# Moving small VectorE work in a three-block attention layer: maxima split, normalisation, class products, value bias

## The edit

The row maxima are kept as f32; the first part is read as the upper half of each word (a bf16 view with a stride), so that a split is two subtractions in place of two casts and two subtractions. The layer norm's last step goes from VectorE to GpSimd. The products of queries with g are 16 further columns of the query weight, made once on GpSimd; VectorE copies 32 numbers in place of two products and a sum. The value bias is multiplied by the output weight once and added to the output bias, and ScalarE copies the cross units' values, as it does the other units'.

```diff
-                t.append(("turn_bias", 0))
+                t += [("turn_bias", 0), ("value_bias", 0)]
...
-        nm = sb("nm", [P, 2, NM])
-        nmr = sb("nmr", [P, NM])
-        mp = sb("mp", [P, 2, 3 * NM], BF16)
+        nm = sb("nm", [P, 2, 3 * NM])
...
+        def upper(g, a, b):
+
+            return nm[:, g % 2, :].bitcast(BF16).rearrange("p (m two) -> p m two", two=2)[:, a:b, 1]
...
-            m, rest_m = nm[:, g % 2, 0:n], nmr[:, 0:n]
-            k = mp[:, g % 2, 0:3 * n].rearrange("p (k m) -> p k m", k=3)
             eng.wait_ge(max_taken, chunk_base[g] + len(max_chunks(g)))
             if half_no[g] >= 2:
                 eng.wait_ge(filled, turn("max_rows", live_halves[half_no[g] - 2]) + 1)
-            link(eng.tensor_copy(k[:, 0], m))
-            if half_no[g] > 0:
-                eng.wait_ge(max_parts, half_no[g])
-            link(eng.tensor_tensor(rest_m, m, k[:, 0], ALU.subtract))
-            link(eng.tensor_copy(k[:, 1], rest_m))
-            eng.tensor_tensor(k[:, 2], rest_m, k[:, 1], ALU.subtract).then_inc(max_parts, 1)
+            k0, k1, k2 = (nm[:, g % 2, n * k:n * (k + 1)] for k in range(3))
+            link(eng.tensor_tensor(k1, k0, upper(g, 0, n), ALU.subtract))
+            eng.tensor_tensor(k2, k1, upper(g, n, 2 * n), ALU.subtract).then_inc(max_parts, 1)
...
-                    for dst, a in ((v_bias[:, :], rows(L0_xattn_bv)), (o_bias[:, 0, :], rows(L0_xattn_bo)),
+                    sp.dma_start(v_col[:, :], L0_xattn_bv.rearrange("(d a) -> d a", a=1)).then_inc(small_in, 16)
+                    for dst, a in ((o_bias[:, 0, :], rows(L0_xattn_bo)),
...
-                    n = 3 * maxima(g)
-                    last = pe.transpose(bench16[0:n, 0:P], mp[:, g % 2, 0:n], identb[:, :])
+                    n = maxima(g)
+                    last = pe.transpose(bench16[0:3 * n, 0:P], upper(g, 0, 3 * n), identb[:, :])
...
+                elif task == "value_bias":
+                    pe.wait_ge(w_in, 16 * 6)
+                    pe.wait_ge(small_in, 16 * 8)
+                    last = pe.matmul(bench[:, 0:D], v_col[:, 0:1].broadcast_to([P, P]), w[:, 1, O, :],
+                                     start=True, stop=True)
...
+                    if UNITS[u][1] == 0:
+                        pe.wait_ge(dir_ready, 1)
                     wait_cleared(pe, "turn_x3", u)
                     for t in range(NT):
-                        last = pe.matmul(bench[:, P * t:P * (t + 1)], xt3[:, UNITS[u][1], P * t:P * (t + 1)],
-                                         w[:, 2, Q, :], start=True, stop=True)
+                        last = pe.matmul(bench[:, S * t:S * t + D + NH], xt3[:, UNITS[u][1], P * t:P * (t + 1)],
+                                         wq_dir[:, :], start=True, stop=True)
...
-                    act.activation(sq[:, :], bench[:, 0:S], ACT.Square).then_inc(sq_ready, 1)
-                elif task == "values" and kind(u) != CROSS:
+                    act.activation(sq[:, :].rearrange("p (t d) -> p t d", t=NT),
+                                   bench.rearrange("p (t c) -> p t c", t=NT)[:, :, 0:D], ACT.Square).then_inc(sq_ready, 1)
+                elif task == "values":
...
-                    dve.wait_ge(max_parts, half_no[g] - 1)
+                    dve.wait_ge(filled, turn("max_rows", live_halves[half_no[g] - 2]) + 1)
...
+                    if i > 0:
+                        dve.wait_ge(xn_ready, i)
...
-                else:
-                    dve.wait_ge(rstd_ready, i + 1)
-                    if i > 0:
-                        before = [k for k in norm_order if norm_order[k] == i - 1][0]
-                        task = ("turn_x3", before - NU - B - 2) if before >= NU else ("turn_x", before)
-                        dve.wait_ge(filled, turn(*task) + 1)
-                    for t in range(NT):
-                        last = dve.tensor_scalar(xn[:, t, :], xr[:, b, t, :], mv[:, t, 0:1], rs[:, t:t + 1],
-                                                 ALU.subtract, ALU.mult)
-                    last.then_inc(xn_ready, 1)
...
-                    if b == 0:
-                        dve.wait_ge(g_pow, 2)
-                    for t in range(NT):
-                        last = dve.tensor_tensor(dg[:, D * t:D * (t + 1)], bench[:, P * t:P * (t + 1)], g_hat[:, :], ALU.mult)
-                    last.then_inc(free, 1)
-                    wait_cleared(dve, task, u)
-                    link(dve.tensor_reduce(dq[:, b, :], dg[:, :].rearrange("p (h d) -> p h d", d=HD), AX.X, ALU.add))
+                    dve.tensor_copy(dq[:, b, :].rearrange("p (t h) -> p t h", t=NT),
+                                    bench.rearrange("p (t c) -> p t c", t=NT)[:, :, D:D + NH]).then_inc(free, 1)
                     dve.tensor_reduce(n2[:, b, :], sq[:, :].rearrange("p (h d) -> p h d", d=HD), AX.X,
                                       ALU.add).then_inc(stats3_ready, 1)
-                elif task == "values":
-                    if kind(u) != CROSS:
-                        return
-                    ready(task, u)
-                    values_free(dve, u)
+                elif task == "value_bias":
+                    ready(task, u)
                     dve.wait_ge(small_in, 16 * 8)
-                    for t in range(NT):
-                        last = dve.tensor_tensor(vv[:, u % 2, t, :, 0:HD],
-                                                 bench[:, P * t:P * (t + 1)].rearrange("p (h d) -> p h d", d=HD),
-                                                 v_bias[:, :].rearrange("p (h d) -> p h d", d=HD), ALU.add)
-                    last.then_inc(free, 1)
+                    dve.tensor_tensor(o_bias[:, 0, :], bench[:, 0:D], o_bias[:, 0, :], ALU.add).then_inc(free, 1)
...
+            def normalise(i, u):
+                b = UNITS[u - NU if u >= NU else u][1]
+                pool.wait_ge(rstd_ready, i + 1)
+                if i > 0:
+                    before = [k for k in norm_order if norm_order[k] == i - 1][0]
+                    task = ("turn_x3", before - NU - B - 2) if before >= NU else ("turn_x", before)
+                    pool.wait_ge(filled, turn(*task) + 1)
+                for t in range(NT):
+                    last = pool.tensor_scalar(xn[:, t, :], xr[:, b, t, :], mv[:, t, 0:1], rs[:, t:t + 1],
+                                              ALU.subtract, ALU.mult)
+                last.then_inc(xn_ready, 1)
...
-                    pool.wait_ge(rstd_ready, 1)
+                    normalise(0, 0)
+                    pool.wait_ge(xn_ready, 1)
...
+                            continue
+                        if i > 0:
+                            normalise(i, u)
+                        if u >= NU or kind(u) == CROSS:
 
                             three = u >= NU
                             b = UNITS[u - NU][1] if three else UNITS[u][1]
                             pool.wait_ge(xn_ready, i + 1)
                             pool.wait_ge(small_in, 16 * 8)
+                            wait_cleared(pool, "value_bias", 0)
...
+                    pool.wait_ge(g_pow, 2)
+                    link(pool.tensor_tensor(w_dir[:, :], w[:, 2, Q, :], g_hat[:, :], ALU.mult))
+                    v = w_dir[:, :].rearrange("p (h d) -> p h d", d=HD)
+                    link(pool.tensor_tensor(v[:, :, 0:4], v[:, :, 0:4], v[:, :, 4:8], ALU.add))
+                    link(pool.tensor_tensor(v[:, :, 0:2], v[:, :, 0:2], v[:, :, 2:4], ALU.add))
+                    link(pool.tensor_tensor(wq_dir[:, D:], v[:, :, 0], v[:, :, 1], ALU.add))
+                    pool.tensor_copy(wq_dir[:, 0:D], w[:, 2, Q, :]).then_inc(dir_ready, 1)
```

More of the change, by code:

```diff
@@ L240, in layer_kernel @@
         qk_bias = sb("qk_bias", [P, 2])
-        v_bias = sb("v_bias", [P, D])
         o_bias = sb("o_bias", [P, 2, D])
@@ L247, in layer_kernel @@
         g_hat = sb("g_hat", [P, D])
+        wq_dir = sb("wq_dir", [P, D + NH])
+        w_dir = sb("w_dir", [P, D])
+        v_col = sb("v_col", [P, 1])
         ident = sb("ident", [P, P])
@@ L280, in layer_kernel @@
         sq = sb("sq", [P, NT * D])
-        dg = sb("dg", [P, NT * D])
         n2 = sb("n2", [P, B, NT * NH])
@@ L310, in layer_kernel @@
             sem, ["x_first", "x_rest", "ctx_in", "w_in", "small_in"])
-        ident_made, consts_made, stacks_zero, qx_made, g_pow = map(
-            sem, ["ident_made", "consts_made", "stacks_zero", "qx_made", "g_pow"])
+        ident_made, consts_made, stacks_zero, qx_made, g_pow, dir_ready = map(
+            sem, ["ident_made", "consts_made", "stacks_zero", "qx_made", "g_pow", "dir_ready"])
         w_lora = [sem("w_lora_qk"), sem("w_lora_vo")]
@@ L884, in take_max @@
                 if i == 0 and half_no[g] >= 2:
-                    dve.wait_ge(max_parts, half_no[g] - 1)
+                    dve.wait_ge(filled, turn("max_rows", live_halves[half_no[g] - 2]) + 1)
                 if what == "reg":
-                    src, dst = bank.rearrange("p (a k) -> p a k", a=2), nm[:, g % 2, NT * HH:]
```

(6 more changed lines are left out.)

## The computation

```python
def layernorm(x): return (x - mean(x)) / sqrt(var(x) + 1e-5)
def lora(x, w, a, b): return x @ w.T + (x @ a.T @ b.T) / 16
# 1: causal attention of 256 tokens, all four weights by lora()
# 2: queries from x, keys and values from ctx; |i - j| <= 64 is kept
q, k, v = x @ Wq + bq, ctx @ Wk + bk, ctx @ Wv + bv
out2 = softmax(mask(q @ k.T / sqrt(8))) @ v @ Wo + bo
# 3: tokens fall into two classes by the cosine of their query with g
sim = mean over heads of (g / |g|) . (q / |q|)     # per token
sim = (sim - sim.min()) / (sim.max() - sim.min())   # over all tokens
pos = sim > 0.9            # a token attends to the 5 first tokens and to its class
x = x + attn1(layernorm(x)); x = x + attn2(layernorm(x), ctx); x = x + attn3(layernorm(x))
```

## The kernel as it stood

| | before |
|---|---|
| times of three runs (us) | 529.3, 530.45, 533.45 |
| profiled execution, span (us) | 529.1 |
| TensorE busy (us, share) | 433.9, 82% |
| VectorE busy | 377.0, 71% |
| ScalarE busy | 290.0, 55% |
| GpSimd busy | 172.4, 33% |
| mean granted TensorE clock | 0.941 |
| maxima on VectorE, L896: 368 of them | 222.2 us, 637 ns each |
| bias sum on GpSimd, L1165, 128x128: 32 of them | 13.9 us, 454 ns each |
| window masks on GpSimd, L1099: 128 of them | 65.0 us, 538 ns each |

### Profiler output for the unedited kernel

How to read it: one execution, slowest core, us unless ns; L and a number is a source line. 1 busy time by engine, 2 the same in 40 slices (tenths; PEclk the granted TensorE clock), 3 DMA queues, 4 the chain that set the end, 5 groups by cost and what they waited for, 6 DMA issues and landing times.

```text
span 529.1 us, 13604 instructions
## 1 busy us (share of the span) xinstructions
PE 433.9 (82%) x4921; PEld 296.0 (56%) x4921; DVE 377.0 (71%) x971; ACT 290.0 (55%) x659; POOL 172.4 (33%) x331
## 2 busy tenths in 40 slices
PE   5367989998998888888888886525499998999996
PEld 3145656665665656666656664311266665766653
DVE  3366788777786798898898884376367776877842
ACT  2104756766665647656665565320166665766773
POOL 8702364223332454564555456210101010010100
PEclk9988999999999999999999999755669999999998
DMA  3584335442453334553455421502113231323100
GB/s 104 157 170 115 68 91 123 105 115 61 96 124 93 67 91 99 127 140 98 105 135 128 93 62 35 120 0 64 34 39 65 48 76 37 78 45 77 38 24 13
DMA packets 56278, 44.41 MB, mean 84 GB/s; under 512 B 10018, under 2 KB 53396, under 8 KB 53908
## 3 DMA queue, kind: packets, MB, share of 16 engines
q1 hardware_dynamic: 56212, 43.54, 35.7%
HBM read 22.96 MB, written 20.55 MB: 82 GB/s over the span
## 4 chain that ended last, share of the span: by engine, by line
PE 42%; DMA 19%; issue 12%; DVE 11%; POOL 8%; ACT 5%; SPq 3%; ACTq 0%; POOLq 0%; DVEq 0%
PE ps_v L612 9%; DMA stk<-part_scr 8%; PE ps_b L547 8%; PE ps_a L566 7%; POOL pr L1099 6%; DMA stk<-cls_scr 5%; DMA max_scr<-mt 4%; DVE nm L896 3%; PE bench L667 2%; PE bench L700 2%; ACT pr L838 2%; PE bench L668 2%; PE bench L639 1%; SPq L459 1%; PE ps_a L580 1%
## 5 line engine op out<-in xcount | busy, mean ns | idle before, releaser
L896 DVE TENSOR_REDUCE nm<-ps_a 128x2 f32<-128x512 f32 (+2 forms) x368 | 222.2, 637 | 59.5 <-PE ps_a L566 58.4
L838 ACT ACTIVATE pr<-ps_b 128x384 f32<-128x384 f32 (+1 forms) x384 | 196.2, 528 | 79.3 <-PE ps_b L547 75.9
L566 PE MATMUL ps_a<-stk 96*128 96x256 bf16 (+2 forms) x768 | 135.0, 267 | 8.1 <-DMA stk<-cls_scr 8.0
L547 PE MATMUL ps_b<-stk 99*128 99x256 bf16 (+2 forms) x768 | 134.8, 259 | 4.8 <-ACT pr L838 4.4
L612 PE MATMUL ps_v<-pr,vv 128*32 128x256 f32 (+2 forms) x1536 | 89.5, 351 | 8.6 <-POOL pr L1099 7.9
L566 PEld LDWEIGHTS ps_a<-stk 96*128 96x128 bf16 x768 | 73.7, 102 | 34.3 <-DMA stk<-cls_scr 12.1
L1099 POOL TENSOR_SCALAR_AFFINE_SELECT pr<-pr 128x256 f32<-128x256 f32 (+1 forms) x128 | 65.0, 538 | 50.0 <-ACT pr L838 49.9
L547 PEld LDWEIGHTS ps_b<-stk 99*128 99x128 bf16 x768 | 64.1, 99 | 26.5 <-ACT pr L838 11.7
L612 PEld LDWEIGHTS ps_v<-pr,vv 128*32 128x32 f32 x1536 | 41.5, 110 | 37.7 <-POOL pr L1099 11.5
L1093 POOL TENSOR_SCALAR_AFFINE_SELECT pr<-pr 128x1024 f32<-128x1024 f32 x32 | 35.1, 1098 | 83.8 <-ACT pr L838 83.8
L777 ACT ACTIVATE mt<-bench 48x128 bf16<-48x128 bf16 (+1 forms) x48 | 12.9, 269 | 65.0 <-PE bench L639 64.9
(11 more groups left out here) (141 smaller groups left out, 537.6 us busy)
## 6 DMA issues: line engine op xcount, KB each, us to landing
stk<-part_scr SPq DMA_DIRECT2D x48, 384.0 KB
part_scr<-parts SPq DMA_DIRECT2D x48, 192.0 KB, 3.1
part_scr<-parts SPq DMA_DIRECT2D x48, 128.0 KB, 2.4
part_scr<-parts SPq DMA_DIRECT2D x48, 64.0 KB, 2.0
stk<-max_scr SPq DMA_DIRECT2D x96, 6.0 KB
out_dram<-xr SPq DMA_DIRECT2D x8, 128.0 KB, 3.7
xr<-in_x_dram SPq DMA_DIRECT2D x1, 896.0 KB, 5.7
max_scr<-mt SPq DMA_DIRECT2D x32, 12.0 KB
```

The costliest lines, as they stand in the source:

```text
L547: last = pe.matmul(ps_b[:, i % 2, at:at + b - a], stk[0:KB, buf, h, 1, t * P:(t + 1) * P], stk[0:KB, buf, h, 0, a:b], start=True, stop=True)
L566: return pe.matmul(dst, stk[0:KA, buf, h, 0, t * P:(t + 1) * P], stk[0:KA, buf, h, 1, a:b], start=start, stop=True, skip_group_check=True)
L838: act.activation(pr[:, i % RING, 0:wd], ps_b[:, i % 2, 0:wd], ACT.Exp, scale=SCALE).then_inc(exp_done, 1)
L896: dve.tensor_reduce(dst, src, AX.X, ALU.max, negate=True).then_inc(max_taken, 1)
```

## Timing with the edit

Slower: a run takes 0.95% more time than it did.

The changed kernel took 536.29 us (median of ten runs, 533.69 to 537.99) against 531.99 us before: ratio 1.0095, 95% interval 1.0065 to 1.0125. It is slower by about 1%, where 508 us was forecast. The profiled execution spans 535.9 us.

The account below looks back on a forecast made before the run. VectorE, busy 27.07 of 30 us, was taken to bound the cross units, TensorE the class units. Gains of 14 (cross units), 2 (causal units) and 6 us (seam) made 22, so 530.45 less 22 gave 508 us, range 496 to 526.

Parts of the forecast that it names:

- relief of VectorE: Cross units: VectorE could finish a unit some 4 us sooner; about 2 us over seven units taken as gain, 14 us.
- A size too small: Cross units: GpSimd takes over four normalisations at 0.45 us each, 1.8 us, between masks that TensorE already waits for.
- The way to the other side: Eight cross units: GpSimd normalisations ahead of masks make value passes some 2 us late, about 545 us; slower given 0.07.
- 2 us were forecast: Causal units: the shorter split also shortens the way to the second pass, 2 us in all.
- the forecast of 6 us: Seam before the class units: without the cast the first GpSimd gap, 5.97 us, should go, about 6 us.
- a hidden price: Seam: GpSimd's gaps of 5.97 and 6.96 us look like an operation's first use after the reduction over partitions.
- 0.6 us of relief for VectorE: Each cross unit: VectorE loses two bias sums of 0.28 us, counted as 0.6 us.

## Review

### Why the prediction was wrong

**The main cause.** The forecast was 508 us; the kernel took 536.29 us against 531.99 before and is 1% slower. Moving the layer norm's last step to GpSimd costs more than the other parts gain. With that step alone put back on VectorE the kernel took 522.87 us, 13.4 us less and 1.6% under the time of before; with that step alone moved in the kernel before it took 548.94 us, 3.2% over. In the cross units (one unit is the windowed attention of one sequence) the cost is TensorE's wait at the transposition of the third block's normalised x: 0.55 us a unit before, 1.45 us after, and 0.4 us again when only the third block's step went back, with the unit at 20.9 us in place of 21.9.

**The step that failed: relief of VectorE was taken for time.** The prediction read the windows so that VectorE, 27.07 us busy of 30, bounds the cross units; it counted 4.2 us of relief a unit and gave about half of it back as time, 2 us a unit over seven units, 14 us of its sum. A unit became 1.1 us longer instead. A busy share says who works, not who is waited for. VectorE's work fell from 18.4 to 15.9 us a unit, by 2.5 us (0.8 from the split, 0.4 from the class products, 0.3 from the value bias, 1.0 from the normalisation), and the unit grew. With the normalisation back on VectorE, 1.5 us of relief were left, and the unit was 20.7 us, 0.1 us under that of before (the cost of the value bias, told below, is in it). A unit is TensorE's 17.9 us of work and its own in-order waits, 2.9 us before and 3.95 us after. Of these 0.3 us a unit was for VectorE's maxima, and that went; the waits for other results of VectorE (0.9 us for the heads, 0.4 to 0.5 us for a remainder of the split of q and k) stayed as they were. What the change was worth had to be read from those waits, one by one: which of them gets shorter, and which engine's new work stands ahead of which wait.

**A size too small.** The prediction priced a normalisation on GpSimd by its bias sum of the same shape, 0.45 us. It takes 0.79 us in the cross units, where VectorE took 0.34 (the prediction's 0.46 is the mean over the whole kernel). That is 1.6 us for the two tiles, in series between the reciprocal deviation and the transposition. The Trainium skill's page "GPSIMD Engine Reference", section 4.1 (Engine selection), advises against GpSimd for elementwise work, puts operations with two inputs at about twice VectorE's time and calls those with one input roughly line-rate. The trace agrees with the advice but not with the last: the normalisation has one input tile and two scalars per partition, and took 2.3 times VectorE's time.

**The way to the other side was named, with the wrong waiter.** It was to be slow normalisations ahead of the masks, at 1 us a tile and 545 us. Less than 1 us sufficed, and the mask wasn't it: with a bias sum of 0.87 us taken out from ahead of the mask the unit stayed at 21.9 us, and with the normalisation back on VectorE the wait for the mask stayed at 1.2 us a unit while the unit fell to 20.7 us.

**The truncated split was worth more than forecast, and the seam for another reason.** The split alone took the kernel before to 521.53 us, with cross units of 20.1 us in place of 20.8, of which some 0.45 us are shorter waits of TensorE; at the end of the causal units, where 2 us were forecast, its trace was 1.2 us ahead, less than traces of kernels with the same instructions up to there differ by. At the seam the forecast of 6 us held: from the reduction over partitions to the end of the first split it is 20.6 us before and 14.3 us after. But the 5.97 us ahead of the cast weren't a hidden price, as the prediction had it; the timeline shows them as a wait for VectorE's maxima. Hidden are the 7.02 us ahead of the first subtraction. So the number came out by luck: the gap that was to go was a true wait, and the gain came from the other one. First the kernel before, then after, GpSimd's timeline:

```profile
360.30 0.21 POOL L1176 COPY qx<-stk 48x40 bf16<-48x40 bf16 x1 [5.99 <-DMA stk<-cls_scr]
366.51 0.20 POOL L366 CAST mp<-nm 128x18 bf16<-128x18 f32 x1 [6.00 <-DVE nm L896]
373.73 0.21 POOL L369 TENSOR_TENSOR nmr<-nm,mp 128x18 f32<-128x18 f32 x1 [7.02 <-issue]
```

```profile
374.00 0.21 POOL L1180 COPY qx<-stk 48x40 bf16<-48x40 bf16 x1 [5.90 <-DMA stk<-cls_scr]
381.56 0.21 POOL L368 TENSOR_TENSOR nm<-nm 128x18 f32<-128x18 f32 x1 [7.34 <-DVE nm L903]
381.84 0.22 POOL L369 TENSOR_TENSOR nm<-nm 128x18 f32<-128x18 f32 x1
```

Before, the subtraction came 7 us after the cast, which itself had waited for the maxima; after, it comes 7.3 us after the copy, so that this time runs beside the maxima. The last maximum of the split ended at 380.2 us, so that only 1.4 us of the gap still show. The gap stands ahead of the first subtraction after the reduction in all ten traces, 7.0 to 8.1 us from the instruction before it. The kept traces hold one more thing there, which the views leave out: two MODIFY_POOL_CONFIG instructions on GpSimd, right behind that instruction in all ten traces, with 6.9 to 8.0 us from the second of them to the subtraction. Another pair stands ahead of the reduction, and none between the reduction and the cast. The same page of the Trainium skill, section 2.1 (Instruction dispatch), tells of a load of about 6 us, with no instruction in the profile, at the first call of a freshly loaded kernel, measured from this same instruction. The traces agree in the instruction and have a longer time; no run leaves the pair out, so that it is the cause of the gap isn't shown.

**The value bias.** It was counted as 0.6 us of relief for VectorE; 0.3 us was measured. ScalarE's copy of the values came to stand ahead of an exponential instead, the mask behind that came 0.6 us later in the unit, and TensorE's wait for the mask rose from 0.65 to 1.2 us a unit. With normalisation and value bias both back, the kernel took 517.92 us, and the unit was 0.7 us shorter than with the normalisation alone back; the intervals of the two ratios to before, 0.973 to 0.985 and 0.980 to 0.989, overlap.

**What stays open.** At ScalarE's last copy of an output in the causal units the changed kernel's trace lay 5.7 us behind. Of this 1.4 us is the start: TensorE's first transposition came at 14.00 us in place of 12.60, since the mask constants on GpSimd now follow a normalisation; it came at 14.00 to 14.03 us in the traces of the three other kernels that are alike up to the last causal unit. The rest isn't pinned down: these four lay 1.9 to 6.7 us behind there, while two that are alike up to there, with VectorE normalising, lay 1.5 us ahead and 2.4 us behind. Much of it arises in the unit in which GpSimd prepares weights, also for the class products, and where TensorE waited 2.4 us for a mask in the changed kernel. Which part of the change causes it isn't shown; a run with the preparation elsewhere wasn't made.

### What to carry to other kernels

Before work is moved off a busy engine, list what the engine that sets the pace waits for, one wait at a time, and see that busy time and waits add up to the stretch; only a shorter wait in that list is time gained. Work moved to an idle engine is priced by its latency in the chain it joins, with a measured time of that very operation there, and by what comes behind it in that engine's own list. Where a change has several parts, time them one by one: here one part alone gave 1.7%, and another took more than that back.

### What the runs showed of the hardware

The normalisation with two scalars per partition took 0.79 us per 128x128 tile on GpSimd, nearly twice its own two-input bias sum of the same size (0.45 us), and 2.3 times VectorE's 0.34 us in the cross units.

The first subtraction on GpSimd after the reduction over partitions started 7.0 to 8.1 us after the instruction before it in all ten traces, with two MODIFY_POOL_CONFIG instructions in between; a cast and a copy between the reduction and those two showed no such gap.

With the normalisation alone moved, a wait of 1.60 us on TensorE was followed by some 3.7 us with a granted clock of 0.53 to 0.56, mostly the 1.2 GHz level, and the cross units took 1.7 us more of matmul time each. In the changed kernel the wait was 1.44 us and the clock of the cross units stayed at 1.00. The lower clock so cost more than the longer wait itself, which was 1.05 us a unit over that of before; whether the length of the wait alone makes the difference between the two kernels no run here shows.
